# Expert stage written out step by step, with rows loaded once, normalised a tile ahead, and high first-layer weights copied to a fixed place

## The chip, the cores and the metric

One NeuronCore of a Trainium2 chip runs the whole program. The metric is device time in microseconds (us) of one execution; the median of several executions counts. The engines are named as the profile names them: PE (TensorE; PEld its weight loads), DVE (VectorE), ACT (ScalarE), POOL (GpSimd), SP (SyncE, which here only issues transfers).

## The reference, cut to what matters

A gated cross-attention layer is followed by a routed feed-forward layer, on 2 x 1024 tokens of width 256. Each token goes to one of 8 experts, the one with the largest router score. The code is about the second line below.

```python
x = x + tanh(g_xattn[0]) * cross_attention(layernorm(x), ctx, fside, Wq, Wk, Wv, Wo)
x = x + tanh(g_ffn[0]) * routed_ffn(layernorm(x), wr, br, w1, b1, w2, b2)

def routed_ffn(x, wr, br, w1, b1, w2, b2):       # w1: 8 x 256 x 1024, w2: 8 x 1024 x 256
    expert_id = argmax(x @ wr + br)
    h = gelu(x @ w1[e] + b1[e])                  # for every expert e
    y = h @ w2[e] + b2[e]
    return y of the token's own expert
```

## The kernel before

The attention stage takes tiles of 128 tokens. At its end each token's row (256 values, then its layer-norm scale and shift and its number) lies in `rowbuf`, a buffer in device memory, sorted by expert. A table stage on DVE then works out, for up to 23 tiles of 128 rows, which expert the tile belongs to (`etab`, and `qtab`, which holds several experts packed in one whole number) and where its rows begin (`rtab`).

The expert stage is a pipeline of 28 steps, written in the order of each engine's instructions by `fsteps`: steps 0 to 11 are written out, steps 12 to 19 are two rounds of a loop of four steps, steps 20 to 27 are written out again. In step s the engines work on different tiles:

- SP loads the rows of tile s+1 into `ra` (L479), and those of tile s-4 a second time into `rb`, both at a place read from `rtab` with `value_load`, an instruction pair that fetches a number from SBUF into a register.
- DVE normalises tile s into `xnf` (L1151). PE transposes tile s-1 (L870, two matmuls). ACT takes the high fp16 half of that out of PSUM into `fxh` (L687), DVE the low half into `fxl` (L1175).
- PE runs the first layer of tile s-2 (L895) and the second layer of tile s-4 (L907), in eight blocks, one for each 128 hidden units: six first-layer matmuls of 128 columns, then two second-layer ones of 512 and 256 columns. The six are high weight x `fxh`, high weight x `fxl` and low weight x `fxh`, for two halves of the width. First-layer weights are the stationary operand; their address depends on the tile's expert, so PE's sequencer computes it in a register (FUSED_REGOPS in the trace). The second layer's weights, the moving operand, have such an address too. PE fetches the packed experts with `value_load` once in four steps (L860).
- ACT applies GELU into `hid` (L697), DVE rounds it to fp16 as `hh` (L1184), POOL forms the rest `hl` (L574).
- DVE adds up the output of tile s-5 in three operations: `yb` (L1160), `yt` (L1167), `yo` (L1170), and POOL scatters `yo` to the output rows named in `ids` (L580). PE may start a second layer only when `yo` of two tiles before has left the PSUM bank.
- In steps 1 to 9 the last eight weight matrices are still being split: ACT makes the high half (L393), DVE the low half (L400), SP loads the next piece of 1 MB into `stage`.

Each engine does its share of step s in the order written, and waits on semaphores for the others.

Of the kernel before, what the change touches and what calls it, by code (L numbers as in the profile page):

```python
# [4 lines left out]
F32 = mybir.dt.float32  # L5
# [8 lines left out]
P = 128  # L14
# [3 lines left out]
def gated_cross_attention_then_routed_ffn(nc, x, ctx_in, ind, g_attn, g_ffn, wq, wk, wv, wo,  # L18
# [43 lines left out]
    FLAG = 5  # L62
    ctx = ExitStack()
    with ctx:
# [77 lines left out]
        ids = sb("ids", [P, 2, 1], I32)  # L142
# [12 lines left out]
        etab = sb("etab", [P, NT], I32)  # L155
# [7 lines left out]
        GROUP = 4  # L163
        DIGITS = GROUP + 2
        QP = -(-(NT + FLAG) // GROUP)
        assert NE ** DIGITS < 2 ** 24
        epad = sb("epad", [P, GROUP * QP + DIGITS], F32)
        qacc = sb("qacc", [P, 2, QP], F32)
        qtab = sb("qtab", [P, QP], I32)
        pad_rows = sb("pad_rows", [P, RW], F32)  # L170
# [18 lines left out]
        ra = sbi("ra", [P, 2, RW], F32)  # L189
        rb = sbi("rb", [P, 2, RW], F32)  # L190
# [6 lines left out]
        yb = sbi("yb", [P, D], F32)  # L197
        yt = sbi("yt", [P, D], F32)
        yo = sbi("yo", [P, 2, D], F32)
# [83 lines left out]
        ld_ra = [sem("ld_ra0"), sem("ld_ra1")]  # L283
        ld_rb = [sem("ld_rb0"), sem("ld_rb1")]
# [8 lines left out]
        f_y = sem("f_y")  # L293
        f_t1 = sem("f_t1")
        f_t2 = sem("f_t2")
        f_yo = sem("f_yo")
        f_id = sem("f_id")
        f_sc = [sem("f_sc0"), sem("f_sc1")]
# [3 lines left out]
        NCONSTS = 13  # L302
# [45 lines left out]
        def fhas(s, lag):  # L348
            return not isinstance(s, int) or 0 <= s - lag < NT
# [92 lines left out]
        def _(sp):  # L442
# [29 lines left out]
            def load_rows(t, buf, sems):  # L472
                r = sp.value_load(rtab[0:1, bass.ds(t, 1)], min_val=0, max_val=NE * CAP)
                if isinstance(t, int) and t == 0:
                    sp.wait_ge(padded, 16 * (PAD_SPLIT[1] + 1))
                    sp.wait_ge(pool_padded, 16 * (NE - PAD_SPLIT[1]))
                    for i in range(ROWS):
                        sp.wait_ge(row_free[i], 16 * (T // ROWS))
                sp.dma_start(buf, rowbuf[bass.ds(r, P), :]).then_inc(sems, 16)  # L479
            for t in range(FIRST):  # L480
                wait(sp, f_xn, t - 1)
                load_rows(t, ra[:, t % 2, :], ld_ra[t % 2])

            def fbody(s, quad):
                par = quad % 2
                if not isinstance(s, int) or FIRST <= s + 1 < NT:
                    wait(sp, f_xn, s)
                    load_rows(s + 1, ra[:, 1 - par, :], ld_ra[1 - par])
                if fhas(s, 4):
                    t = s - 4  # L490
                    wait(sp, f_yo, t - 1)
                    wait(sp, f_id, t - 1)
                    load_rows(t, rb[:, par, :], ld_rb[par])
                if isinstance(s, int) and s - 1 in AT_FSTEP and AT_FSTEP[s - 1] + 2 < NP:
                    load_piece(AT_FSTEP[s - 1] + 2)
            fsteps(sp, fbody)


        @block.gpsimd
        def _(pool):  # L500
# [13 lines left out]
            pool.memset(epad[:, :], 0.0).then_inc(consts, 1)  # L514
# [12 lines left out]
            pool.wait_ge(ids_set, ROWS)  # L527
            pool.memset(row[:, :, D + 3:D + 4], 0.0).then_inc(consts, 1)
# [39 lines left out]
            def fbody(s, quad):  # L568
                par = quad % 2
                if fhas(s, 2):  # L570
                    t = s - 2
                    pool.wait_ge(f_hh, t + 1)
                    wait(pool, f_y, t - 1)
                    pool.tensor_tensor(hl[:, par, :, :], hid[:, par, :, :], hh[:, par, :, :],  # L574
                                       ALU.subtract).then_inc(f_hl, 1)
                if fhas(s, 5):
                    pool.wait_ge(f_id, s - 5 + 1)
                    pool.wait_ge(f_yo, s - 5 + 1)
                    pool.sem_inc(passed, 1)
                    pool.indirect_dma_start(outf[:, :], bass.IndirectOffsetOnAxis(ids[:, 1 - par, :], 0),  # L580
                                            yo[:, 1 - par, :], None, bounds_check=NTOK - 1,
                                            oob_is_err=False).then_inc(f_sc[1 - par], 16)
            fsteps(pool, fbody)
            for i in range(2):
                pool.wait_ge(f_sc[i], 16 * ((NT + 1 - i) // 2))
# [3 lines left out]
        def _(act):  # L589
# [91 lines left out]
            def fbody(s, quad):  # L681
                par = quad % 2
# [6 lines left out]
                if fhas(s, 2):  # L689
                    t = s - 2  # L690
                    e = act.value_load(etab[0:1, bass.ds(t, 1)], min_val=0, max_val=NE - 1)
# [9 lines left out]
                if isinstance(s, int) and s in AT_FSTEP:  # L701
                    high_of_piece(AT_FSTEP[s])
            fsteps(act, fbody)


        @block.tensor
        def _(pe):
# [142 lines left out]
            packed = [None]  # L850
# [4 lines left out]
            def fbody(s, quad):  # L855
                par = quad % 2

                if quad == 0:
                    group = s // GROUP
                    packed[0] = pe.value_load(qtab[0:1, bass.ds(group, 1)], min_val=0,  # L860
                                              max_val=NE ** DIGITS - 1)

                def e_of(digit):
                    return packed[0] // NE ** digit % NE
                if fhas(s, 1):
                    t = s - 1
                    pe.wait_ge(f_xn, t + 1)
                    wait(pe, f_xl, t - 1)
                    for k in range(DK):
                        ins = pe.transpose(ps[1 - par][:, k * P:(k + 1) * P], xnf[:, 1 - par, k * P:(k + 1) * P],  # L870
                                           ident[:, :])
                    ins.then_inc(f_xt, 1)


                if fhas(s, 4):
                    t = s - 4
                    e_out = e_of(quad)
                    if isinstance(s, int) and s < FPEEL:
                        pe.wait_ge(w_lo, 2 * e_out + 2)
                    pe.wait_ge(f_hl, t + 1)  # L880
                    wait(pe, f_yo, t - 1)
                if fhas(s, 2):
                    t = s - 2
                    e_in = e_of(2 + quad)
                    if isinstance(s, int) and s < FPEEL:
                        pe.wait_ge(w_lo, 2 * e_in + 1)
                    pe.wait_ge(f_xl, t + 1)
                    wait(pe, f_ge, 2 * (t - 1))
                for c in range(FC):
                    if fhas(s, 2):  # L890
                        hb = ps[2 + 2 * par + c // (FC // 2)]
                        dst = hb[:, (c % (FC // 2)) * P:(c % (FC // 2) + 1) * P]
                        for k in range(DK):
                            for i, (q, r) in enumerate(((0, fxh), (0, fxl), (1, fxh))):
# [318 lines left out]
```

## Time and profile before

| | us |
|---|---|
| median of 3 runs (lowest to highest) | 364.64 (364.23 to 366.05) |
| the profiled execution's own time | 365.92 |
| its span, first to last instruction | 364.1 |
| expert stage, first transposes to the end of the span | 208.4 to 364.1 |
| PE busy in the span | 317.7 (87%) |
| DVE busy in the span | 262.5 (72%) |

The span is what the profile's views divide. A matmul's recorded duration covers its way through the array, so the distance between the starts of successive matmuls, not their duration, tells the pace of PE.

### The profile page before, as it was taken

To read this page: it belongs to the slowest core of one execution; us is meant where nothing else is said; L and a number is where in the kernel's file an instruction comes from. 1 tells how busy PE (TensorE), PEld (TensorE's weight loads), DVE (VectorE), ACT (ScalarE), POOL (GpSimd) and SP (SyncE) were. 2 spreads that over 40 slices of the span, in tenths; PEclk is the share of its full clock that TensorE was granted. 3 is DMA by queue.
4 is the path that set the end of the run, shared out by engine and by line. 5 is a ranking of instruction groups with operands and counts; after the bars stand their busy time and mean duration, and the time that the engine had idled before them with its cause. 6 is when DMAs were issued, how large, how long until landed. Compare 5 with 4: busy or idle time off the path is not lost.

```text
span 364.1 us, 9729 instructions
## 1 busy us (share of the span) xinstructions
PE 317.7 (87%) x2824; PEld 249.6 (69%) x2825; DVE 262.5 (72%) x727; ACT 218.2 (60%) x851; POOL 154.6 (42%) x135
## 2 busy tenths in 40 slices
PE   4998997989999999999882098999999989999980
PEld 3897764668788877878771086767767767777740
DVE  2799754789899999899856358999774665565742
ACT  1359478997979999899600177767434434534310
POOL 8052022234444455454413312455564544555652
PEclk9999999999999999999897589999999999999997
DMA  5940240331304141331405545486312121211110
GB/s 194 361 170 0 88 145 0 131 130 33 147 29 156 36 146 49 127 131 60 160 31 159 161 137 177 174 285 193 89 55 67 47 75 49 78 50 49 33 39 1
DMA packets 27825, 38.61 MB, mean 106 GB/s; under 512 B 3145, under 2 KB 23717, under 8 KB 27653
## 3 DMA queue, kind: packets, MB, share of 16 engines
q1 hardware_dynamic: 22245, 30.94, 26.1%
q0 software_dynamic: 2016, 4.63, 3.8%
q10 hardware_dynamic: 3520, 2.49, 2.4%
q8 instruction: 23, 0.38, 0.4%
q14 instruction: 21, 0.17, 0.1%
HBM read 32.62 MB, written 6.34 MB: 107 GB/s over the span
## 4 chain that ended last, share of the span: by engine, by line
PE 50%; DVE 27%; ACT 10%; issue 5%; DMA 3%; POOL 2%; SPq 1%; DVEq 0%; ACTq 0%; POOLq 0%
PE ps L895 19%; PE ps L907 16%; ACT WALL L637 6%; DVE ptl L1101 5%; DVE mx L1020 4%; DVE WALL L400 3%; PE ps L730 2%; PE ps L750 2%; PE ps L767 2%; PE ps L831 2%; PE ps L870 2%; ACT WALL L393 1%; DVE xn L1075 1%; PE ps L797 1%; DVE row L1037 1%
## 5 line engine op out<-in xcount | busy, mean ns | idle before, releaser
L895 PE MATMUL ps<-fxh,WALL 128*128 128x128 f16 x736 | 94.7, 222 | 2.1 <-issue 1.2
L697 ACT ACTIVATE hid<-ps,b1c 128x128 f32<-128x128 f32 x184 | 52.6, 369 | 63.4 <-PE ps L895 63.4
L637 ACT ACTIVATE WALL<-ps,nb 128x77 f32<-128x77 f32 x256 | 79.1, 363 | 13.6 <-DVE nb L1027 13.6
L895 PEld LDWEIGHTS ps<-fxh,WALL 128*128 x736 | 65.9, 99 | 26.1 <-issue 5.9
L574 POOL TENSOR_TENSOR hl<-hid,hh 128x1024 f16<-128x1024 f32 x23 | 50.2, 2181 | 75.9 <-DVE hh L1184 75.9
L895 PE MATMUL ps<-fxl,WALL 128*128 128x128 f16 x368 | 73.5, 221 | 0.0
L907 PE MATMUL ps<-WALL,hh 128*128 x184 | 69.3, 381 | 1.9 <-DVE yo L1170 1.8
L556 POOL TENSOR_TENSOR WALL<-WALL,rz 128x1232 f32<-128x1232 f32 x16 | 36.0, 2250 | 68.8 <-DVE rz L1088 68.8
L637 ACT ACTIVATION_READ_ACCUMULATOR WALL<-ps,nb 128x1 f32 x256 | 62.2, 244 | 0.0
L907 PE MATMUL ps<-WALL,hl 128*128 x184 | 49.8, 273 | 0.0
L797 PE MATMUL ps<-WALL,xth 128*128 128x462 f16 (+1 forms) x192 | 48.5, 336 | 0.4 <-ACT WALL L637 0.4
L831 PE MATMUL ps<-vwh,pth 128*128 128x256 f16 x160 | 43.9, 274 | 1.0 <-DVE row L1037 1.0
L831 PE MATMUL ps<-vwl,pth 128*128 128x256 f16 x160 | 43.8, 274 | 0.0
L1184 DVE CAST hh<-hid 128x1024 f16<-128x1024 f32 x23 | 15.9, 691 | 38.7 <-ACT hid L697 38.7
L831 PE MATMUL ps<-vwh,ptl 128*128 128x256 f16 x160 | 43.8, 273 | 0.0
L400 DVE SCALAR_TENSOR_TENSOR WALL<-stage,WALL 128x1024 f16<-128x1024 f32 (+1 forms) x22 | 38.8, 1764 | 0.0
L895 PEld LDWEIGHTS ps<-fxl,WALL 128*128 x368 | 36.4, 99 | 1.7
L393 ACT ACTIVATE WALL<-stage 128x2048 f16<-128x2048 f32 (+1 forms) x20 | 32.8, 1642 | 1.7 <-DMA stage<-in_L_ffn_w_dram 1.7
L797 PE MATMUL ps<-WALL,xtl 128*128 128x462 f16 (+1 forms) x96 | 32.3, 336 | 0.0
L1020 DVE TENSOR_REDUCE mx<-ps 128x6 f32<-128x462 f32 (+1 forms) x48 | 27.8, 580 | 1.4 <-PE ps L797 1.4
L1170 DVE SCALAR_TENSOR_TENSOR yo<-yt,gates,rb 128x256 f32<-128x256 f32 x23 | 26.9, 1172 | 0.8
L797 PEld LDWEIGHTS ps<-WALL,xth 128*128 128x128 f16 x192 | 18.7, 102 | 12.8 <-ACT WALL L637 1.3
(143 smaller groups left out, 582.5 us busy)
## 6 DMA issues: line engine op xcount, KB each, us to landing
stage<-in_L_ffn_w_dram SPq DMA_DIRECT2D x16, 1024.0 KB, 5.2
ra<-rowbuf SPq DMA_DIRECT2D x23, 130.0 KB
rb<-rowbuf SPq DMA_DIRECT2D x23, 130.0 KB, 2.1
WALL<-in_x_dram SPq DMA_DIRECT2D x4, 512.0 KB, 11.1
xr<-in_x_dram ACTq DMA_DIRECT2D x16, 128.0 KB, 2.0
WALL<-in_L_xattn_Wq_dram SPq DMA_DIRECT2D x1, 1024.0 KB, 10.1
WALL<-in_L_xattn_Wv_dram SPq DMA_DIRECT2D x1, 1024.0 KB, 10.9
WALL<-in_L_xattn_Wo_dram SPq DMA_DIRECT2D x1, 1024.0 KB, 11.9
```

The costliest lines, as they stand in the source:

```text
L393: nc.scalar.activation(hi, src, ACT.Copy, scale=(SC_W1, SC_W2)[p % 2]).then_inc(w_hi, 2 // parts)
L400: ins = nc.vector.scalar_tensor_tensor(lo, src, (SC_W1, SC_W2)[p % 2], hi, ALU.mult, ALU.subtract)
L556: pool.tensor_tensor(pv, pv, rz[:, par, :].unsqueeze(2).to_broadcast([P, H, KEYS]), ALU.mult).then_inc(s_nm, 1)
L574: pool.tensor_tensor(hl[:, par, :, :], hid[:, par, :, :], hh[:, par, :, :], ALU.subtract).then_inc(f_hl, 1)
L637: ins = act.activation(probs[:, par, h * KEYS:(h + 1) * KEYS], S[g][:, (h - h0) * KEYS:(h - h0 + 1) * KEYS], ACT.Exp, bias=nb[:, h:h + 1], ...
L697: ins = act.activation(hid[:, par, cc, :], ps[2 + 2 * par + g][:, c * P:(c + 1) * P], ACT.Gelu, bias=b1c[:, bass.ds(e * FC + cc, 1)], scal ...
L797: ins = pe.matmul(S[g][:, 0:nh * KEYS], l[:, k, xs], r[:, par, k, cols], start=(k == 0 and i == 0), stop=(k == DK - 1 and i == 2))
L831: ins = pe.matmul(O[:, 0:D], l[:, pb, c, :], r[:, pb, c, :], start=(c == 0 and i == 0), stop=(c == KC - 1 and i == 2))
L895: ins = pe.matmul(dst, part_of(e_in, q * WE + k * F + c * P, P), r[:, par, k, :], start=(k == 0 and i == 0), stop=(k == DK - 1 and i == 2))
L907: ins = pe.matmul(dst, l, part_of(e_out, at, n), start=(c == 0 and i == 0), stop=(c == FC - 1 and i == 1))
L1020: dve.tensor_reduce(mx[:, h0:h0 + nh], S[g][:, 0:nh * KEYS].rearrange("p (h k) -> p h k", k=KEYS), X_AXIS, ALU.max).then_inc(s_mx, 1)
L1170: dve.scalar_tensor_tensor(yo[:, other, :], yt[:, :], gates[:, 3:4], rb[:, other, 0:D], ALU.mult, ALU.add).then_inc(f_yo, 1)
```

## The change

All 28 steps are written out, for every engine. Each engine loads three packed numbers, eight experts each, into registers once (`experts`) and takes the expert of a tile from them; DVE builds these by a product with powers of 8 (`epow`, filled by eight new memsets of POOL at the start of the program) and a sum.

Rows are loaded once, three tiles ahead, into a ring of eight buffers `rr`. DVE normalises tile s+1 in step s (`normal`), adds the expert's bias row to the residual ahead of time, in place (`f_pre`), and then needs two operations instead of three for the output. Output buffers and id columns no longer come in twos. PE transposes tile s in step s, between the second-layer matmuls of blocks 6 and 7 (`turned`), waits for `hl` only after block 0 of the first layer, and for the GELU of two tiles before by halves. The last tile's `hh` and `hl` are made by DVE alone, in halves.

From tile 10 on SP copies the expert's high first-layer weights (512 KB) inside SBUF into `w1c`, one of two fixed places, a step ahead; PE reads them there at an address known when the program is built. The low first-layer weights and those of the second layer keep their computed address.

```diff
-        def fsteps(eng, body):
-            for s in range(FPEEL):
-                body(s, s % GROUP)
-            with eng.Fori(FPEEL // GROUP, NT // GROUP) as q:
-                for r in range(GROUP):
-                    body(GROUP * q + r, r)
-            for s in range(NT - NT % GROUP, NT + FLAG):
-                body(s, s % GROUP)
+        def fsteps(body):
+            for s in range(NT + FLAG):
+                body(s, s % 2)
+        def experts(eng):
+            regs = [eng.value_load(qtab[0:1, q:q + 1], min_val=0, max_val=NE ** DIGITS - 1) for q in range(QP)]
+            return lambda t: regs[t // DIGITS] // NE ** (t % DIGITS) % NE
...
+            for i in range(ROWS):
+                sp.wait_ge(row_free[i], 16 * (T // ROWS))
+            sp.wait_ge(padded, 16 * (PAD_SPLIT[1] + 1))
+            sp.wait_ge(pool_padded, 16 * (NE - PAD_SPLIT[1]))
+            def load_rows(t):
+                r = sp.value_load(rtab[0:1, t:t + 1], min_val=0, max_val=NE * CAP)
+                sp.dma_start(rr[:, t % RING, :], rowbuf[bass.ds(r, P), :]).then_inc(ld_r[t % SEMS], 16)
+            for t in range(AHEAD):
+                load_rows(t)
...
+            def copy_high(t):
+                if t < FPEEL:
+                    sp.wait_ge(w_hi, 2 * (2 * expert(t) + 1))
+                wait(sp, f_h, 2 * (t - 1) if t >= COPIED + 2 else 0)
+                sp.dma_start(w1c[:, t % 2, :], wflat[:, 0:(NE - 1) * EXP + WE][:, bass.ds(expert(t) * EXP, WE)])                    .then_inc(w_cp[t % 2], 16)
+            def fbody(s, par):
+                if s + AHEAD < NT:
+                    sp.wait_ge(f_xn, s + 1)
+                    wait(sp, f_yo, s + AHEAD - RING + 1)
+                    load_rows(s + AHEAD)
+                if s - 1 in AT_FSTEP and AT_FSTEP[s - 1] + 2 < NP:
                     load_piece(AT_FSTEP[s - 1] + 2)
+                if COPIED <= s < NT:
+                    copy_high(s)
...
+            for d in range(DIGITS):
+                pool.memset(epow[:, :, d:d + 1], float(NE ** d)).then_inc(consts, 1)
...
+            def turned(t, k):
+                if k == 0:
                     pe.wait_ge(f_xn, t + 1)
                     wait(pe, f_xl, t - 1)
+                ins = pe.transpose(ps[t % 2][:, k * P:(k + 1) * P], xnf[:, t % 2, k * P:(k + 1) * P], ident[:, :])
...
+                    if s - 2 >= COPIED:
+                        pe.wait_ge(w_cp[par], 16 * ((s - COPIED) // 2))
+                    pe.wait_ge(f_xl, s - 2 + 1)
                 for c in range(FC):
+                    half, low = c // (FC // 2), c % (FC // 2)
                     if fhas(s, 2):
+                        t = s - 2
+                        if low == 0:
+                            wait(pe, f_ge, 2 * (t - 2) + half + 1)
...
+                            high = w1c[:, par, at:at + P] if t >= COPIED else part_of(e_in, at, P)
+                            low_part = part_of(e_in, WE + at, P)
+                            for i, (w, r) in enumerate(((high, fxh), (high, fxl), (low_part, fxh))):
+                                ins = pe.matmul(dst, w, r[:, par, k, :],
                                                 start=(k == 0 and i == 0), stop=(k == DK - 1 and i == 2))
...
+                        if t < NT - 1:
+                            if c == 0:
+                                pe.wait_ge(f_hl, t + 1)
+                        elif low == 0:
+                            pe.wait_ge(f_last, half + 1)
...
+                    if fhas(s, 0) and fhas(s, 2) and c in (6, 7):
+                        turned(s, c - 6)
...
             def fbody(s, par):
                 if fhas(s, 5):
+                    t = s - 5
+                    dve.wait_ge(f_pre, t + 1)
+                    wait(dve, f_sc[t % OUTS], 16 * (t // OUTS))
                     dve.wait_ge(f_y, t + 1)
...
+                    dve.scalar_tensor_tensor(rr[:, t % RING, 0:D], y[:, D:2 * D], gate_s[:, :],
+                                             rr[:, t % RING, 0:D], ALU.mult, ALU.add).then_inc(f_t1, 1)
                     dve.wait_ge(f_t1, t + 1)
+                    dve.scalar_tensor_tensor(yo[:, t % OUTS, :], y[:, 0:D], gate_s[:, :],
+                                             rr[:, t % RING, 0:D], ALU.mult, ALU.add).then_inc(f_yo, 1)
...
                     low_of_piece(AT_FSTEP[s - 1])
...
+                    dve.scalar_tensor_tensor(r[:, 0:D],
+                                             b2t[:, :, :].rearrange("p e d -> p (e d)")[:, bass.ds(expert(t) * D, D)],
+                                             gates[:, 3:4], r[:, 0:D], ALU.mult, ALU.add).then_inc(f_pre, 1)
+                    dve.tensor_copy(ids[:, t, :], r[:, D + 2:D + 3]).then_inc(f_id, 1)
+                if s + 1 < NT:
+                    normal(s + 1)
+                if 0 <= s - 2 < NT - 1:
                     t = s - 2
                     dve.wait_ge(f_ge, 2 * (t + 1))
                     wait(dve, f_y, t - 1)
                     dve.tensor_copy(hh[:, par, :, :], hid[:, par, :, :]).then_inc(f_hh, 1)
+                elif s - 2 == NT - 1:
+                    t = s - 2
+                    wait(dve, f_y, t - 1)
+                    for half in range(2):
+                        c = slice(half * FC // 2, (half + 1) * FC // 2)
+                        dve.wait_ge(f_ge, 2 * t + half + 1)
+                        dve.tensor_copy(hh[:, par, c, :], hid[:, par, c, :]).then_inc(f_hh, 1)
+                        dve.wait_ge(f_hh, t + half + 1)
+                        dve.tensor_tensor(hl[:, par, c, :], hid[:, par, c, :], hh[:, par, c, :],
+                                          ALU.subtract).then_inc(f_last, 1)
```

## Rows read from the trace of the kernel before

**Rows 1.** The chain of waits from 195 us on, its shares by line.

```profile
by line: PE ps L895 40.7%; PE ps L907 33.3%; issue 4.9%; PE ps L870 3.2%; ACT hid L697 1.4%; SPq L468 1.4%; DMA ra<-rowbuf 1.2%; DVE yo L1170 1.2%; DMA out_dram<-yo,ids 1.2%; DMA rowbuf<-pad_rows 1.2%; DVE yt L1167 0.7%; POOL out_dram L580 
```

**Rows 2.** The same chain in time, steps 17 to 19: start, us, what.

```profile
300.87 0.58 PE ps L895 x6
...
302.01 0.34 PE ps L895 x6
...
302.67 0.34 PE ps L895 x6
...
306.63 0.22 PE ps L870 x2
306.85 0.39 PE ps L895 x6
...
312.47 0.39 PE ps L895 x6
```

**Rows 3.** The chain again: steps 3, 4 and 12, and before step 24.

```profile
214.97 4.27 PE ps L895 x48
...
220.52 0.61 PE ps L895 x6
...
270.06 0.60 PE ps L895 x6
...
341.58 0.57 issue
```

**Rows 4.** Line L895: address operations of PE sequencer, ns min/median/max.

```profile
L895 PEldq FUSED_REGOPS  x736: 46/46/168, 210.2 to 347.2; - x184
```

**Rows 5.** DVE in order of time, step 6: start, us, what.

```profile
234.03 0.69 DVE L1184 CAST hh<-hid 128x1024 f16<-128x1024 f32 x1
...
235.87 1.44 DVE L1170 SCALAR_TENSOR_TENSOR yo<-yt,gates,rb 128x256 f32<-128x256 f32 x1
...
237.57 2.27 DVE L400 SCALAR_TENSOR_TENSOR WALL<-stage,WALL 128x2048 f16<-128x2048 f32 x1
239.77 0.68 DVE L1184 CAST hh<-hid 128x1024 f16<-128x1024 f32 x1
```

**Rows 6.** Costliest groups on the page: count, busy us, mean ns, idle before.

```profile
L574 POOL TENSOR_TENSOR hl<-hid,hh 128x1024 f16<-128x1024 f32 x23 | 50.2, 2181 | 75.9 <-DVE hh L1184 75.9
```

**Rows 7.** PE in order of time, second layer of the last two tiles.

```profile
347.54 0.61 PE L907 MATMUL ps<-WALL,hh 128*128 x2
...
352.33 0.39 PE L907 MATMUL ps<-WALL,hh 128*128 x1 [1.79 <-DVE yo L1170]
...
354.72 0.38 PE L907 MATMUL ps<-WALL,hh 128*128 x1
```

**Rows 8.** DVE in order of time, at the end.

```profile
348.89 0.69 DVE L1184 CAST hh<-hid 128x1024 f16<-128x1024 f32 x1 [3.14 <-ACT hid L697]
...
350.64 1.44 DVE L1170 SCALAR_TENSOR_TENSOR yo<-yt,gates,rb 128x256 f32<-128x256 f32 x1
...
354.18 0.15 DVE L1165 CAST ids<-rb 128x1 int32<-128x1 f32 x1 [1.46 <-DMA out_dram<-yo,ids]
...
356.80 0.49 DVE L1170 SCALAR_TENSOR_TENSOR yo<-yt,gates,rb 128x256 f32<-128x256 f32 x1
```

**Rows 9.** The chain in order of time, before the first rows arrive.

```profile
206.20 0.28 SPq L473
...
206.92 2.14 DMA ra<-rowbuf
```

**Rows 10.** All engines in order of time, start of the program.

```profile
4.19 0.10 POOL L528 MEMSET row<- 128x4 f32 x1
...
4.35 0.78 PE L718 MATMUL ps<-ident,stage 77*128 77x77 f32 x4 [4.35 <-POOL row L528]
```

**Rows 11.** Transfers by line: count, KB each, median us to landing.

```profile
stage<-in_L_ffn_w_dram SPq DMA_DIRECT2D x16, 1024.0 KB, 5.2
...
rb<-rowbuf SPq DMA_DIRECT2D x23, 130.0 KB, 2.1
```

More of the change, by code:

```diff
@@ L282, in gated_cross_attention_then_routed_ffn @@
         n_ok = sem("n_ok")
-        ld_ra = [sem("ld_ra0"), sem("ld_ra1")]
-        ld_rb = [sem("ld_rb0"), sem("ld_rb1")]
+        ld_r = [sem(f"ld_r{i}") for i in range(SEMS)]
         f_xn = sem("f_xn")
@@ L470, in _ @@
             sp.wait_ge(rows_ok, 1)
[L472 to L494, printed above, removed]
+            for i in range(ROWS):
+                sp.wait_ge(row_free[i], 16 * (T // ROWS))
@@ L679, in _, with fbody @@
             act.wait_ge(tabs_ok, 1)
-            def fbody(s, quad):
-                par = quad % 2
+            expert = experts(act)
+            def fbody(s, par):
                 if fhas(s, 1):
@@ L690, in fbody @@
                     t = s - 2
-                    e = act.value_load(etab[0:1, bass.ds(t, 1)], min_val=0, max_val=NE - 1)
+                    e = expert(t)
                     wait(act, f_hl, t - 1)
@@ L849, in _ @@
             pe.wait_ge(tabs_ok, 1)
-            packed = [None]
+            expert = experts(pe)
             def part_of(e, at, n):
                 return wflat[:, at:at + (NE - 1) * EXP + n][:, bass.ds(e * EXP, n)]
[L855 to L866, printed above, removed]
+            def turned(t, k):
+                if k == 0:
@@ new lines, in _, with normal @@
+            link(dve.tensor_tensor(packs, epad[:, :, :], epow[:, :, :], ALU.mult))
+            link(dve.tensor_reduce(qsum[:, :], packs, X_AXIS, ALU.add))
+            dve.tensor_copy(qtab[:, :], qsum[:, :]).then_inc(tabs_ok, 1)
+            dve.tensor_scalar(gate_s[:, :], gates[:, 3:4], 1.0 / SC_W2, None, ALU.mult)
+            dve.wait_ge(tabs_ok, 1)
+            expert = experts(dve)
+            def normal(t):
+                r = rr[:, t % RING, :]
+                wait(dve, f_xt, t - 1)
+                dve.wait_ge(ld_r[t % SEMS], 16 * (t // SEMS + 1))
+                dve.tensor_scalar(xnf[:, t % 2, :], r[:, 0:D], r[:, D:D + 1], r[:, D + 1:D + 2],
+                                  ALU.mult, ALU.add).then_inc(f_xn, 1)
@@ L1153, in fbody @@
+            def fbody(s, par):
                 if fhas(s, 5):
-                    t, other = s - 5, 1 - par
-                    e = dve.value_load(etab[0:1, bass.ds(t, 1)], min_val=0, max_val=NE - 1)
+                    t = s - 5
+                    dve.wait_ge(f_pre, t + 1)
+                    wait(dve, f_sc[t % OUTS], 16 * (t // OUTS))
                     dve.wait_ge(f_y, t + 1)
-                    if isinstance(s, int) and t == 0:
-                        dve.wait_ge(ld_b2, 16)
-                    wait(dve, f_yo, t)
@@ L1166, in fbody @@
[L1166 to L1171 removed]
+                    y = ps[6 + t % 2]
```

150 lines of the change are left out of this document (66 added, 84 removed).

## The prediction, made before the changed kernel was run

> **What bounds the kernel now.** I read the chain of waits first, restricted to the time after the attention stage. The two matmul lines of the expert stage, L895 and L907, hold 74% of it, and "issue", time in which an engine waits for nothing the profile shows, another 4.9% [rows 1]. So PE sets this stage, and DVE, ACT and the transfers do not, apart from its two ends. The reader is to see that PE is not held by another engine but still loses time.
>
> Where it loses it shows in the chain in order of time. In the middle of a step a block (six first-layer matmuls, two second-layer ones) takes 302.67 - 302.01 = 0.66 us. Eight of them and the transposes (0.22) make 5.50 us, which I take as the floor of a step. But step 17 takes 306.85 - 300.87 = 5.98, step 18 takes 312.47 - 306.85 = 5.62 [rows 2]. The excess sits in the first block: its six first-layer matmuls take 0.58 or 0.39 where the later ones take 0.34 [rows 2].
>
> Why it cannot be made up is told by step 3, which has no second layer. Its 48 matmuls take 4.27 us, 0.53 a block, though six of them need only 0.34 [rows 3, 2]. What is left to set this pace is the sequencer: each block there has four address computations (736 over 23 tiles and eight blocks) [rows 4], so one of them costs with its surroundings about 0.53 / 4 = 0.133 us. Its recorded 46 ns is only a part. A full block has a fifth, for the second layer: 5 x 0.133 = 0.67, as much as the array needs (0.66). The sequencer therefore never gets ahead, and what it does at a step's start (waits, experts, every fourth step a `value_load`) is paid in full. The fetch alone is 0.57 us of "issue" before step 24 [rows 3].
>
> **The change part by part.** The whole is cut at four starts of PE: step 4 at 220.52, step 12 at 270.06 [rows 3], the second layer of tile 21 (step 25) at 347.54, and the last one at 352.33 [rows 7].
>
> *Start of the program.* Eight new memsets stand on POOL's queue ahead of the one (L528) that PE waits for with its first matmul. At the recorded 0.10 for such a small one [rows 10] they cost at most 0.8; at least nothing, if what follows PE has slack. I take the middle: -0.4.
>
> *First rows.* SP's `value_load` for tile 0 now stands behind the waits for the padding, not ahead of them. From the start of such a fetch to its transfer takes 206.92 - 206.20 = 0.72 [rows 9], of which some 0.1 is paid now too. No other work covers it: DVE, PE and ACT all stand waiting for these rows. -0.6.
>
> *Steps 2 and 3.* The same blocks, without the fetch ahead of step 4: +0.6 [rows 3]. The three `value_load`s that each engine now does at once fall into the wait for the rows.
>
> *Steps 4 to 11*, now 270.06 - 220.52 = 49.54, 6.19 each. Tiles before the tenth keep five address computations a block. What goes is the fetch (steps 8 and 12), the loop's entry, and some of the waits at the head of a step. Without these, PE should take the mean of steps 17 and 18, 5.80 [rows 2]. DVE is the second limit here: up to step 9 it works without a break, from one `hh` to the next in 239.77 - 234.03 = 5.74 [rows 5]. It keeps as many operations. The new order changes which of them collides with POOL's `hl`: now `yo` takes 1.44 [rows 5] instead of 0.49 at the end, where POOL is idle [rows 8], a loss of 0.95. Afterwards the output operations read PSUM and finish sooner, so the low half of the weights (2.27) [rows 5] starts inside `hl` (2.18) [rows 6] and loses about as much, while the bias operation behind it runs free. So 5.74 to 5.9 for DVE, and 5.95 a step for both with some jitter: 47.6, +1.9. Bounds: 0 if DVE loses what PE wins; 49.54 - 8 x 5.74 = +3.6 if all goes well.
>
> The row shows an operation with two SBUF inputs three times as long beside POOL's [rows 5, 8]. The Trainium skill, SBUF — State Buffer, section "SBUF: two separate sides", says that such an operation and a GpSimd operation that reads SBUF exclude each other for a whole instruction. By that rule the low half starts only when `hl` is done, and I estimate a DVE cycle of 6.1 and 1 us less gain than in my sum.
>
> *Steps 12 to 24*, now 347.54 - 270.06 = 77.48. Two of five address computations of a block go, as the high weights lie at a fixed place: 3 x 0.133 = 0.40, well under the 0.66 of the array. The sequencer gains up to 0.26 a block, 2 us a step, and pays the head of the next step, under 0.7, out of that. Then a step is 5.50, and the last two, without transposes, 5.28: 11 x 5.50 + 2 x 5.28 = 71.1, +6.4. Lower bound: the address work is not what held the first block, only the fetches go, and steps stay at 5.80: 75.0, +2.5. I take the upper end, since steps 3 and 18 both point to the sequencer.
>
> What must arrive in time is the copy. The new wait stands on PE's queue ahead of a whole step. The copy is issued when the first layer of step s ends and is needed at the start of step s+2, one step later. Transfers of 130 KB land after 2.1 us, of 1024 KB after 5.2 [rows 11]; by a straight line 512 KB lands after 3.4. Ends: 2.1 and 5.2, both under 5.5. So it costs nothing; if it needed 6.5, a step would take (6.5 + 5.3) / 2 = 5.9, as there are two places. SP has one row load and its fetch ahead of it, about 1.1, done before the copy may go.
>
> *The end.* Now the last `hh` starts at 348.89, 1.35 after step 25 began; the output of tile 20 stands behind it on DVE and frees PSUM only at 350.64 + 1.44, so PE idles until 352.33 [rows 7, 8]. Afterwards DVE does half an `hh` (0.35), half an `hl` and two output operations (0.42 each). Half an `hl` on DVE is not in the trace; between a 256-wide operation (0.49) [rows 8] and half of POOL's (1.09) [rows 6] I take 0.65. The first half's pair runs partly ahead of it and delays it by some 0.2. So PE starts 3.7 after step 25 instead of 4.79: +1.1. Then the last output: now PE's last matmul ends at 354.72 + 0.38 = 355.10, and `yo` at 356.80 + 0.49 = 357.29 [rows 7, 8], because tile 21's `ids` stood waiting until 354.18 for the scatter of tile 19 [rows 8]. With four output buffers that wait goes, and two operations remain after PE: about 1.0 instead of 2.19, +1.2. Together +2.3, between +1.5 and +2.6. The scatter and what follows it stay.
>
> **Sum.** -0.4 - 0.6 + 0.6 + 1.9 + 6.4 + 2.3 = 10.2 us. Against the profiled span, 364.1 becomes 353.9; its own time 365.92 becomes 355.7. The median of the runs shown lies 1.3 under the profiled one, so 364.64 becomes 354.4.
>
> **Rivals.** *The array, not the sequencer, holds the step*: copying gives nothing beyond the lost fetches, steps 12 to 24 stay at 5.80 and the sum is 3.9 less, 358.3. For it speaks that array and sequencer need nearly the same (0.66 and 0.67); against it, that the loss is in the first block alone.
>
> *DVE takes over in steps 4 to 9*: both the low half and the bias operation collide with `hl`, the cycle is 5.74 + 0.95 = 6.7, and six steps cost 4.5 more than my 5.95: 358.9. Against it: the bias operation stands behind the low half, which outlasts `hl`.
>
> *Early steps reach DVE's 5.74 and the start costs nothing*: 1.7 + 0.4 better, 352.3.
>
> *Slower: the copy comes late.* PE then waits at the head of each copied step, and steps take (landing + 5.3) / 2. It eats the whole gain when these reach 6.24, at a landing of 7.2 us; at 8, steps of 6.65 make 86.5 instead of 71.1, and the time 369.8. Against it: even 1024 KB lands in 5.2 [rows 11], and row loads and scatters are the only other traffic then. For it: no copy from SBUF to SBUF is in the trace.
>
> **Chances.** Forecast 0.55 (own range 353 to 356.5), array holds 0.17, DVE takes over 0.12, better early steps 0.08, late copy 0.05, something that cancels the gain to nothing 0.03. The range from 351.8 to 359.6 takes in the first four and leaves out 0.08, and some of each case's spread. Half a per cent (1.8 us) is what a measurement can tell from no change: faster 0.91, same 0.04, slower 0.05.
>
> **What would show it.** In the profile after: about a quarter fewer address computations on L895's successor (13 tiles x 16 gone of 736); from step 12 on, steps of 5.5 with equal blocks, the first included, and no "issue" between them; steps 4 to 9 at 5.9 with DVE full; no wait of PE on the copy, its landing near 3.4; the first row transfer 0.6 later; PE's idle before the last second layer near 0.8 instead of 1.79. It is wrong if steps 12 to 24 stay at 5.8, if PE waits for `w1c`, or if DVE's cycle in steps 4 to 9 goes over 6.2.

## The result, and the profile after

The changed kernel takes 353.23 us (median, 352.85 to 355.52) against 364.55 for the kernel before in the same comparison: a ratio of 0.9691, interval 0.9648 to 0.9733. The forecast was 354.4, in a range of 351.8 to 359.6. The profiled execution took 355.52, with a span of 353.8; it is the longest of the runs shown, so it is compared with the profiled execution of before by stretches. From the first matmul of step 2 to the end of the span it is 142.3 instead of 153.8, 11.5 less; the medians differ by 11.3.

| stretch (PE) | before | after | gain | forecast |
|---|---|---|---|---|
| padding landed to first matmul of step 2 | 4.65 | 5.31 | -0.66 | -0.6 |
| steps 2 and 3 | 10.23 | 9.53 | +0.70 | +0.6 |
| steps 4 to 11 | 49.54 | 47.26 | +2.28 | +1.9 |
| steps 12 to 24 | 77.48 | 70.83 | +6.65 | +6.4 |
| second layer of step 25 to that of step 26 | 4.79 | 3.76 | +1.03 | +1.1 |
| PE's last matmul ended to `yo` ended | 2.19 | 1.14 | +1.05 | +1.2 |

The stretches of after come from its first matmuls of step 2 (211.43), step 4 (220.96) and step 12 (268.22) and from the rows below; those of before are in the prediction, except the start of its step 2, 210.29, and the landing of its padding, 205.64. The rows at 347.54 and 339.05 each begin with the last matmul of step 24, 0.22 ahead of step 25; in the gains this cancels.

In both executions PE, which had waited for its rows, begins step 2 at the lower of its two clock levels, granted 0.5 (1.2 GHz, not 2.4): until 216.97 here, until 212.79 before. That does not show in the gain of steps 2 and 3. At the lower clock step 2 took 5.52 and step 3 then 4.01, together 9.53; in the run with the row fetch first (below), where the lower clock ended at 211.81, they took 4.72 and 4.75, together 9.47.

The chain of waits from 195 us on, its shares by line: the two matmul lines hold 69% where they held 74% [rows 1], and the load of a piece, over which the chain now runs in steps 4 and 5, has 3.8%. PE does not stand still for that load: the two steps take 5.82 and 6.01, like those behind them.

```profile
by line: PE ps L901 35.9%; PE ps L916 33.0%; issue 5.1%; DMA stage<-in_L_ffn_w_dram 3.8%; PE ps L869 2.9%; DVE WALL L403 1.6%; SPq L471 1.5%; DMA rowbuf<-pad_rows 1.4%; DMA rr<-rowbuf 1.3%; ACT hid L707 1.1%; PE ps L791 0.6%; POOL out_dram 
```

The same chain in order of time, steps 17 to 19, the first six matmuls of each step and of one later block:

```profile
301.38 0.34 PE ps L901 x6
...
302.04 0.34 PE ps L901 x6
...
306.87 0.34 PE ps L901 x6
...
312.37 0.33 PE ps L901 x6
```

The first block takes 0.34 like the others; before it took 0.58 and 0.39 [rows 2]. From 301.38 to 306.87 is 5.49, then 5.50. There is no "issue" between the steps. In the eleven steps 12 to 22 all are 5.50.

Lines L901 and `w1c`: the address operations of PE's sequencer (736 in [rows 4]), and the landing of the copies.

```profile
L901 PEldq FUSED_REGOPS  x528: 46/46/166, 211.3 to 337.5; - x176
...
DMA to landing us min/median/max: 2.9/3.0/4.4
```

208 of 736 address operations are gone, 13 tiles x 16. Copies land after 3.0 us, the latest after 4.4; PE waits for none of them.

DVE in order of time, step 6, to be read beside [rows 5]:

```profile
235.49 0.68 DVE L1200 CAST hh<-hid 128x1024 f16<-128x1024 f32 x1
...
236.60 0.48 DVE L1174 SCALAR_TENSOR_TENSOR yo<-ps,gate_s,rr 128x256 f32<-128x256 f32 x1
...
237.34 3.19 DVE L403 SCALAR_TENSOR_TENSOR WALL<-stage,WALL 128x2048 f16<-128x2048 f32 x1
...
241.47 0.68 DVE L1200 CAST hh<-hid 128x1024 f16<-128x1024 f32 x1
```

POOL in order of time, step 6 and a later step:

```profile
236.25 2.13 POOL L582 TENSOR_TENSOR hl<-hid,hh 128x1024 f16<-128x1024 f32 x1 [3.61 <-DVE hh L1200]
238.54 2.89 POOL L589 DMA_INDIRECT out_dram<-yo,ids  x1 [0.15 <-issue]
...
294.32 1.00 POOL L589 DMA_INDIRECT out_dram<-yo,ids  x1 [0.15 <-issue]
```

`yo` is back at 0.48; the low half now starts inside `hl` and takes 3.19 instead of 2.27. The cycle is 5.98 here, and DVE looks full. That look is tested below.

The end, PE and then DVE in order of time, beside [rows 7] and [rows 8]:

```profile
339.05 0.59 PE L916 MATMUL ps<-WALL,hh 128*128 x2
...
342.81 0.39 PE L916 MATMUL ps<-WALL,hh 128*128 x1 [0.78 <-DVE yo L1174]
...
345.20 0.38 PE L916 MATMUL ps<-WALL,hh 128*128 x1
```

```profile
339.46 0.50 DVE L1207 CAST hh<-hid 128x512 f16<-128x512 f32 x1 [2.72 <-PE ps L916]
340.00 0.69 DVE L1209 TENSOR_TENSOR hl<-hid,hh 128x512 f16<-128x512 f32 x1
...
342.19 0.48 DVE L1174 SCALAR_TENSOR_TENSOR yo<-ps,gate_s,rr 128x256 f32<-128x256 f32 x1
...
346.24 0.48 DVE L1174 SCALAR_TENSOR_TENSOR yo<-ps,gate_s,rr 128x256 f32<-128x256 f32 x1
```

PE idles 0.78 instead of 1.79, and nothing waits for a scatter any more.

### The profile page after: what moved, and what is told of

It reads as the page before. It is cut to its first block, busy times and chain, and to the rows that moved or that the text cites. A ratio compares the mean times of both kernels' runs of the same rounds, so it can differ in the third digit from the quotient of the medians.

```text
span 353.8 us, 9138 instructions
## 1 busy us (share of the span) xinstructions
PE 313.1 (89%) x2824; PEld 250.3 (71%) x2824; DVE 260.1 (74%) x726; ACT 217.6 (62%) x851; POOL 158.8 (45%) x142
## 4 chain that ended last, share of the span: by engine, by line
PE 44%; DVE 30%; ACT 10%; issue 5%; DMA 5%; SPq 2%; POOL 2%; DVEq 0%; ACTq 0%; POOLq 0%
PE ps L901 16%; PE ps L916 15%; ACT WALL L646 6%; DVE ptl L1112 5%; DVE mx L1031 5%; DVE WALL L403 4%; PE ps L841 2%; DMA WALL<-in_L_xattn_Wk_dram 2%; PE ps L777 2%; DMA stage<-in_L_ffn_w_dram 2%; ACT WALL L396 2%; DVE xn L1086 1%; PE ps L807 1%; PE ps L869 1%; DVE row L1048 1%
## 5 line engine op out<-in xcount | busy, mean ns | idle before, releaser
L901 PE MATMUL ps<-fxh,WALL 128*128 128x128 f16 x528 | 82.2, 225 | 0.5 <-DVE fxl L1181 0.3
L582 POOL TENSOR_TENSOR hl<-hid,hh 128x1024 f16<-128x1024 f32 x22 | 46.7, 2125 | 59.0 <-DVE hh L1200 59.0
L901 PEld LDWEIGHTS ps<-fxh,WALL 128*128 x528 | 50.0, 101 | 9.9 <-issue 3.3
L403 DVE SCALAR_TENSOR_TENSOR WALL<-stage,WALL 128x1024 f16<-128x1024 f32 (+1 forms) x22 | 43.5, 1977 | 0.0
L901 PE MATMUL ps<-fxl,w1c 128*128 128x128 f16 x208 | 40.2, 219 | 0.0
L901 PE MATMUL ps<-fxh,w1c 128*128 128x128 f16 x208 | 40.2, 219 | 0.0
L1200 DVE CAST hh<-hid 128x1024 f16<-128x1024 f32 x22 | 15.1, 688 | 28.5 <-ACT hid L707 28.5
L589 POOL DMA_INDIRECT out_dram<-yo,ids x23 | 30.3, 1318 | 8.5 <-issue 5.1
L901 PE MATMUL ps<-fxl,WALL 128*128 128x128 f16 x160 | 33.3, 228 | 0.0
```

The lines of the kernel that those rows point to most:

```text
L403: ins = nc.vector.scalar_tensor_tensor(lo, src, (SC_W1, SC_W2)[p % 2], hi, ALU.mult, ALU.subtract)
L901: ins = pe.matmul(dst, w, r[:, par, k, :], start=(k == 0 and i == 0), stop=(k == DK - 1 and i == 2))
```

## The experiments

The theory: in the expert stage PE's sequencer, with five address computations a block, keeps pace with the array and no more, so whatever it does at the head of a step is paid; with three it runs ahead, and the head is hidden. Rivals: the array holds the step; DVE holds the early steps; the copy gives nothing that the removed fetches do not. In all of them "mean of steps 12 to 22" is from first matmul to first matmul, divided by 11: 5.99 before, 5.50 after.

**Without the copy.** One constant changed.

```diff
-    COPIED = 10
+    COPIED = NT
```

> The changed kernel without the copies: every tile's high first-layer weights keep the computed address, everything else stays. Theory 1 (PE's sequencer has no slack while each block has five address computations, so whatever it does at the head of a step is paid; the copy gives it slack): steps 12 to 24 go from 5.50 back to about 5.8, 13 x 0.3 = 3.9 us, time 357.1, with a first block longer than the others. Theory 2 (the gain of these steps comes from the removed fetches, the loop and the earlier normalisation; the array sets 5.5): steps stay at 5.5, time 353.2 within 0.5.

355.28 us, ratio 0.9742 (0.9699 to 0.9784). The mean of steps 12 to 22 is 5.63: neither 5.80 nor 5.50. The chain, first blocks of three steps and a later one:

```profile
294.22 0.33 PE ps L901 x6
...
296.87 0.34 PE ps L901 x6
...
299.77 0.34 PE ps L901 x6
...
305.42 0.34 PE ps L901 x6
```

The steps are 5.55 and 5.65, with a few hundredths lost here and there; no first block is longer than the others, although theory 1 expected that. So the copy by itself is worth 0.13 a step, 1.7 us over thirteen, of the 6.65 of this stretch. The larger part came from elsewhere, and the next runs look for it.

**Copying the low weights as well** (1 MB a tile, into the buffers of the pieces, free by then).

```diff
-                            high = w1c[:, par, at:at + P] if t >= COPIED else part_of(e_in, at, P)
-                            low_part = part_of(e_in, WE + at, P)
+                            high = w1both[:, par, at:at + P] if t >= COPIED else part_of(e_in, at, P)
+                            low_part = w1both[:, par, WE + at:WE + at + P] if t >= COPIED else part_of(e_in, WE + at, P)
```

> The changed kernel with the low first-layer weights copied as well (1024 KB a tile, into the stage buffer, which is free by then): one address computation a block is left. Theory 1: the array holds the step already, so nothing more is won: 5.50 a step, 353.2 within 0.5; the transfer lands after 4.2 us by the slope from 130 KB (2.1) to 512 KB (3.0), which is still ahead of its need. Rival (the copy is near its limit and the doubled one is late): with a landing of 6 us a step takes (6 + 5.3) / 2 = 5.65, 13 x 0.15 = 2 us more, and PE is seen waiting for it.

354.74 us, ratio 0.9697 (0.9663 to 0.9731); steps of 5.50, as with three computations a block: 5.50 is the array's. One step, 15, took 6.36: PE stood waiting for the next copy, which had been issued at 283.84.

```profile
289.56 0.69 issue
290.26 0.50 PE ps L901 x6
```

Of that copy 15 of its 16 parts had landed by 288.33 and the last at 290.17, 6.3 us after the issue, where it usually takes 4.8. This is the rival of the late copy, in one step of thirteen, at twice the size.

**One and three extra fetches a step** (copy kept), ahead of PE's wait for the copy in steps 12 to 24; `range(3)` in the second kernel.

```diff
                     if s - 2 >= COPIED:
                         pe.wait_ge(w_cp[par], 16 * ((s - COPIED) // 2))
+                        for _ in range(1):
+                            pe.value_load(qtab[0:1, 0:1], min_val=0, max_val=NE ** DIGITS - 1)
```

> The changed kernel with one more register fetch (not used) on PE at the head of each of steps 12 to 24, about 0.6 us of its sequencer each. Theory 1: the sequencer is about 1.2 us ahead of the array there, so the fetch is hidden: steps 5.50, span 353.8. Theory 2 (no slack): 13 x 0.57 = 7.4 us more, span 361.

> As the run with one more fetch, with three at the head of each of steps 12 to 24, about 1.9 us of PE's sequencer. Theory 1: more than the lead of some 1.2 us, so about 0.7 us a step comes through: steps 6.2, span 363. Theory 2 (no slack): 13 x 1.9 = 25 us more, span 378.

One fetch: 355.63 us (one run); steps 13 to 22 are 5.50, the fetch is hidden. Only the first two cost something, where the sequencer has no lead yet: step 11, at whose end the first stands, takes 6.78 instead of 5.76, and step 12 takes 5.76 instead of 5.50. Three: 367.18 us (one run), from step 13 to 22 steps of 6.16 to 6.28, and 7.97 for step 11. Step 12 takes 7.93, but not by its fetches alone: after PE had stood idle for 2.05 us, its clock was granted at 0.5 (1.2 GHz) from 270.71 to 274.12, and blocks took 1.28 there instead of 0.66. The step in the view by stretch; the third number from the end, 0.78, is the granted clock:

```profile
269.11:277.04 7.93, 7.57 (x66) 5.60 (x67) 2.39 (x5) 1.80 (x7) 2.71 (x2) 0.78 0.12 33
```

The chain of the run with one fetch and of that with three, at the heads of two steps:

```profile
295.99 0.34 PE ps L903 x6
...
301.49 0.33 PE ps L903 x6
```

```profile
295.39 0.36 issue
295.76 0.62 PE ps L903 x6
...
301.59 0.36 issue
301.95 0.58 PE ps L903 x6
```

With a lead a fetch costs nothing, until three of them use the lead up; then "issue" is back between the steps [rows 3], and the first block takes the 0.6 of the kernel before [rows 2, 3]. From step 13 on the array has the same load and the full clock in both runs, so it is the sequencer that is seen here.

**The kernel before, its loop written out**, fetches kept.

```diff
-            for s in range(FPEEL):
-                body(s, s % GROUP)
-            with eng.Fori(FPEEL // GROUP, NT // GROUP) as q:
-                for r in range(GROUP):
-                    body(GROUP * q + r, r)
-            for s in range(NT - NT % GROUP, NT + FLAG):
+            for s in range(NT + FLAG):
```

> The kernel before, with its loop over steps 12 to 23 written out and nothing else changed (PE still fetches the packed experts every fourth step). Theory A, the fetches and the work at a step's head are what steps 12 to 24 lost beyond the copy: only the loop's entry and its three turns go, at most 0.3 us each, so about 1 us less than before (363.6), and steps 12 to 23 keep a mean near 5.9. Theory B, the loop itself (addresses worked out from the step's register, the turns) cost the 0.36 us a step: steps go to 5.62 and the time to 360.5.

363.02 us, ratio 0.9947 (0.9923 to 0.9970). Steps without a fetch keep a mean of 5.81, those with one take 6.27 to 6.41; the mean of steps 12 to 22 is 5.91. Gained are 0.56 in step 11 and 0.78 in step 15, the loop's entry and first turn. Theory A, then. The chain at a fetch:

```profile
290.47 0.16 issue
290.63 0.41 PE ps L865 x2
291.04 0.19 issue
291.23 0.60 PE ps L890 x6
```

**Transposes back at the head** (without the copy).

```diff
-                if fhas(s, 0) and not fhas(s, 2):
+                if fhas(s, 0):
                     for k in range(DK):
                         turned(s, k)
...
-                    if fhas(s, 0) and fhas(s, 2) and c in (6, 7):
-                        turned(s, c - 6)
```

> The changed kernel without its copy of high weights, and with PE's two transposes back at the head of each step. Without the copy but with the transposes behind blocks 6 and 7 a step of the middle took 5.62 us. If it is the place of the transposes (ahead of the first block, with their wait) that cost the kernel before its 0.18 us in a step without a fetch, steps go back to 5.80 and the time to 357.5. If the place costs nothing, since the sequencer does the same work either way, steps stay at 5.62 and the time at 355.3.

366.34 us, ratio 1.0029 (1.0002 to 1.0057), which neither theory expected. Steps 12 to 22 stay at 5.60: there the place costs nothing. The loss is in steps 3 to 9, five of which take 7.36 to 8.02. PE's waits between 218 and 268 us:

```profile
PE ps L869 <- DVE xnf L1159: 6.7, 4, 3.1
```

These waits are 6.7 of the 10.4 us that steps 3 to 9 lose against the run without the copy. The 8.02 of step 4 is not a wait: behind the longest one, in which PE stood idle for 3.05 us, its clock was granted at 0.5 from 222.28 to 229.10.

In DVE's new order the normalisation stands behind the low half of the weights (in the kernel before it stood ahead of it). Transposes at the head ask for it too early; behind blocks 6 and 7 they come 4.8 to 4.9 us later and find it ready. The two moves belong together: without the second, the time is 11 us above that of the run without the copy.

**Waits back at the head** (without the copy; transposes left where the change puts them).

```diff
+                    if s - 4 < NT - 1:
+                        pe.wait_ge(f_hl, s - 4 + 1)
                     wait(pe, f_yo, s - 4 - 1)
...
                     pe.wait_ge(f_xl, s - 2 + 1)
+                    wait(pe, f_ge, 2 * (s - 3))
...
-                        if low == 0:
-                            wait(pe, f_ge, 2 * (t - 2) + half + 1)
```

> The changed kernel without its copy of high weights, and with PE's waits for hl and for both halves of the GELU back at the head of the step, as in the kernel before; the transposes stay behind blocks 6 and 7. Each is long satisfied when PE comes to it. Without the move a step of the middle takes 5.62 us, and the unrolled kernel before took 5.81 in a step without a fetch. Theory A, what PE's sequencer does at the head is paid in full: one more wait instruction, about 0.12 us by their spacing in the trace, and steps of 5.73 to 5.81. Theory B, satisfied waits are free: 5.62.

358.23 us (one run); the mean of steps 12 to 22 is 5.75. First blocks, by the chain:

```profile
296.70 0.43 PE ps L902 x6
...
302.44 0.41 PE ps L902 x6
```

Each of these steps has one more wait instruction on PE's queue (three instead of two, as up to two semaphores share one), and it is 0.12 longer, although nothing is waited for. In steps 4 to 11 the moved waits fit into the instructions that are there, and the mean stays at 5.92. Theory A.

**The waits for split weights in all steps** (without the copy). `w_lo` counts the pieces whose low half is made.

```diff
-                    if s < FPEEL:
-                        pe.wait_ge(w_lo, 2 * e_out + 2)
+                    pe.wait_ge(w_lo, 2 * e_out + 2)
...
-                    if s < FPEEL:
-                        pe.wait_ge(w_lo, 2 * e_in + 1)
+                    pe.wait_ge(w_lo, 2 * e_in + 1)
```

> The changed kernel without its copy of high weights, and with PE's two waits for the split weights (on w_lo, against a number worked out from the tile's expert) kept in all steps instead of the first twelve. From step 12 on they are long satisfied. They bring three more instructions to the head of a step. Theory A, PE's sequencer holds every step that has five address computations a block, and steps 4 to 11 are longer than those of the middle by these waits alone: steps 12 to 22 go from 5.62 to 5.92, the time from 355.3 to 358.9. Theory B, steps 4 to 11 are longer because weights are still loaded and split beside them: steps 12 to 22 stay at 5.62.

360.63 us (one run); the mean of steps 12 to 22 is 5.94. First blocks:

```profile
291.54 0.60 PE ps L899 x6
...
297.44 0.57 PE ps L899 x6
```

The steps of the middle have become those of the start (5.91 in the changed kernel) by these two satisfied waits alone, with no weights being split beside them. Theory A.

**DVE relieved in steps 1 to 9**: half of each low piece is made, the rest set to zero.

```diff
+            nc.vector.memset(lo[:, n:], 0.0)
+            hi, lo, src = (v[:, 0:n] for v in (hi, lo, src))
...
-                    low_of_piece(AT_FSTEP[s - 1])
+                    low_half(AT_FSTEP[s - 1])
```

> The changed kernel, but in steps 1 to 9 DVE makes only half of each low weight piece and fills the other half with zeros (that half of the low weights is left out, so the output is not the reference's); DVE's cycle then needs about 1.2 us less. If DVE's own work is the bound of steps 4 to 9 and PE's sequencer the close second, these steps go from 5.93 to 5.8 and the time falls by 0.8 us. If PE's sequencer already holds them, they stay at 5.9; if DVE alone does, they fall to 5.62, as the steps of the middle without the copy did, and the time by 1.9 us.

354.28 us (one run); steps 4 to 9 are 5.84 to 5.97, a mean of 5.91, the same as in the changed kernel. DVE in order of time, step 6:

```profile
234.42 0.42 DVE L1189 TENSOR_TENSOR fxl<-ps,fxh 128x256 f16<-128x256 f32 x1 [0.47 <-ACT fxh L705]
...
235.30 1.16 DVE L414 SCALAR_TENSOR_TENSOR WALL<-stage,WALL 128x1024 f16<-128x1024 f32 x1
...
238.34 0.69 DVE L1208 CAST hh<-hid 128x1024 f16<-128x1024 f32 x1 [0.87 <-ACT hid L715]
```

DVE now idles 1.3 us in a cycle, and PE goes no faster. A full DVE was not the bound; with the run before, PE's sequencer was.

**The row fetch ahead of the padding's waits**, for tile 0.

```diff
-            for i in range(ROWS):
-                sp.wait_ge(row_free[i], 16 * (T // ROWS))
-            sp.wait_ge(padded, 16 * (PAD_SPLIT[1] + 1))
-            sp.wait_ge(pool_padded, 16 * (NE - PAD_SPLIT[1]))
...
                 r = sp.value_load(rtab[0:1, t:t + 1], min_val=0, max_val=NE * CAP)
+                if t == 0:
+                    for i in range(ROWS):
+                        sp.wait_ge(row_free[i], 16 * (T // ROWS))
+                    sp.wait_ge(padded, 16 * (PAD_SPLIT[1] + 1))
+                    sp.wait_ge(pool_padded, 16 * (NE - PAD_SPLIT[1]))
```

> The changed kernel, but SP fetches the first tile's row number ahead of its waits for the padding, as the kernel before did. If the fetch behind the waits is what made the first row transfer start 0.7 us later after the padding landed, the gap from the landing to the transfer goes from 0.9 us back to about 0.15 and the time falls by 0.7 us, to 352.5. If something else covers those rows (the tables, or the experts' fetches), the gap closes but nothing is won: 353.2.

352.78 us, ratio 0.9679 (0.9649 to 0.9710). The chain of this run, and then that of the changed kernel, from the padding's transfer on:

```profile
201.79 2.14 DMA rowbuf<-pad_rows
204.21 0.36 SPq L482
...
208.63 3.99 PE ps L901 x42
```

```profile
203.85 2.27 DMA rowbuf<-pad_rows
206.26 0.28 SPq L481
...
207.01 0.36 SPq L482
...
211.43 4.66 PE ps L901 x42
```

From the landing to the transfer 0.28 instead of 0.89, and to the first matmul 4.7 instead of 5.31. The gain of 0.6 is in the trace; the medians differ by 0.45, which their intervals do not separate.

**The last tile like the others**, `hh` in one piece by DVE, `hl` by POOL.

```diff
-                if 0 <= s - 2 < NT - 1:
+                if 0 <= s - 2 < NT:
```

> The changed kernel, but the hidden units of the last tile are rounded by DVE in one piece and their rest is made by POOL, as for the other tiles. In the changed kernel the last second layer starts 3.55 us after the one before. If the halves on DVE are what shortened this wait: one hh of 0.55, then POOL's hl of 1.06 or more with nothing beside it, both ahead of the first block, so the last second layer starts about 0.7 us later (4.2 to 4.3 after the one before) and the time grows by as much. If only the other changes at the end (the output's operations, the bias added ahead) count, it stays at 3.55.

354.53 us (one run). PE, second layer of the last tile:

```profile
337.32 0.38 PE L916 MATMUL ps<-WALL,hh 128*128 x1
...
341.83 0.39 PE L916 MATMUL ps<-WALL,hh 128*128 x1 [1.53 <-POOL hl L582]
```

4.51 between the two second layers instead of 3.76, and PE waits for `hl` of POOL, not for `yo`. The halves on DVE bring 0.75 of the 1.03.

**A version with three edits**: the row fetch first, as above, the copy from tile 8 on, and on ACT the high half of a piece ahead of the GELU:

```diff
-    COPIED = 10
+    COPIED = 8
...
+                if s - 1 in AT_FSTEP:
+                    high_of_piece(AT_FSTEP[s - 1])
...
-                if s in AT_FSTEP:
-                    high_of_piece(AT_FSTEP[s])
```

> The changed kernel with three edits: the first row number fetched ahead of the waits for the padding (0.7 us), the copy of high weights from tile 8 on instead of tile 10 (two more steps at 5.50 instead of 5.9: 0.6 us), and ACT's high half of a loaded piece put behind the rounding of the next step's rows, so that its wait for the piece no longer holds those (up to 0.5 us in steps 4 and 5). Sum 1.8 us: 351.4. If DVE's low half, which waits for that high half, then ends its cycle later, steps 4 to 9 grow from 5.95 to 6.1 and only 0.9 is left: 352.3.

352.68 us, ratio 0.9670 (0.9638 to 0.9702). Steps 10 and 11 take 5.59 and 5.50 instead of 6.06 and 5.76; steps 4 to 9 stay at 5.91, since the sequencer holds them and not ACT. The trace shows two gains, 0.6 at the start (landing to transfer 0.28 instead of 0.89) and 0.7 in steps 10 and 11; the medians of four and six runs cannot tell this version from the changed kernel.

## Why the prediction came out, and which terms were mis-sized

**Start.** The 0.4 for the memsets was mis-sized; they cost nothing that the trace shows. PE's second group of matmuls, which in the kernel before waited for a transfer, starts at 6.00 instead of 5.99. The kernel after and then the kernel before, start of the program:

```profile
4.18 0.32 POOL L536 MEMSET epow<- 128x3 f32 x8
...
4.58 0.77 PE L728 MATMUL ps<-ident,stage 77*128 77x77 f32 x4 [4.58 <-POOL row L537]
6.00 1.39 PE L740 MATMUL ps<-stage,WALL 128*128 128x154 f32 x4 [0.65 <-DVE stage L939]
```

```profile
5.99 1.37 PE L730 MATMUL ps<-stage,WALL 128*128 128x154 f32 x4 [0.86 <-DMA WALL<-in_L_xattn_Wk_dram]
```

The eight take 0.32 together, not 0.10 each, and PE's first matmul starts 0.23 later than in the kernel before [rows 10]; the wait for the transfer had room for that. The times of the expert stage's start could not tell: the kernel before and its unrolled form are the same up to step 2 and reach its first matmul at 210.29 and 208.14. The row fetch cost 0.66 against 0.6, and the run with the fetch first shows it to be the cause.

**Steps 4 to 11.** The forecast of 5.95 a step met 5.91, but one of its two reasons failed, and that the number was met is in part luck. DVE was called "the second limit", with a cycle of 5.74 to 5.9. The new collision came as foreseen, and `hh` follows `hh` after 5.95 to 5.98; but DVE relieved of half its low pieces leaves PE where it was. What holds these steps are the two waits on `w_lo` against a register's value: in the middle of the stage steps take 5.94 with them and 5.63 without. The prediction put these steps at the 5.80 of steps that have no such waits and added DVE's jitter for the rest; the runs make it 5.63 and 0.3 for the waits. So the rival "DVE takes over" was weighed on the wrong engine.

The rule cited there, of the Trainium skill, SBUF — State Buffer, section "SBUF: two separate sides", describes the collision well: the low half begins at 237.34, `hl` ends at 238.38, and the low half ends 2.15 later, about its time in the kernel before (2.27 [rows 5]). The cycle came out at 5.98 against the 6.1 estimated by that rule, and its price here was nothing, as DVE was not the bound. The same section says that a transfer issued by GpSimd cannot get its descriptors written while DVE runs an operation in a two-port mode. The trace shows the same delay beside an operation with two SBUF inputs: a scatter begun inside the low half took 2.89 and ended 0.9 after it, against 1.00 without. All four begun inside one took 2.86 to 2.89, and in the run with half pieces four took 1.90 to 1.95, each ending 0.9 after DVE's operation.

**Steps 12 to 24.** 6.65 against 6.4, and the mechanism stood: address operations fewer, blocks equal, no "issue", the copy in time. The mis-sized term is the lower bound, "the address work is not what held the first block, only the fetches go, and steps stay at 5.80", and with it the rival "the array holds" at 5.80 and 358.3. Without the copy, steps are 5.63, not 5.80. So the forecast put 3.9 us on the copy (75.0 against 71.1), where removing it from the changed kernel costs these steps 1.7. Two things were mis-sized:

- An address computation was put at 0.53 / 4 = 0.133. In the runs without the copy the address operations of PE's queue start 0.124 apart (in the run without the copy, step 17, at 293.922, 294.047 and 294.171). Five make 0.62, under the 0.66 of the array, so the sequencer does win 0.04 a block, 0.3 a step, and works off part of the head from that.
- The moved waits were costed at nothing in these steps. They take one instruction from the head, 0.12 a step.

Of the 0.49 that a step lost, the runs name, in the order in which they undo the change: the loop 0.08 (5.99 to 5.91), the fetches 0.10 (to the 5.81 of a step without one), 0.06 that no run separates (to 5.75), the waits 0.12 (to 5.63), the copy 0.13 (to 5.50). These shares hold in this order only. With the copy in place an extra fetch in every step is free, so the copy is the stronger of two remedies for one bottleneck; how much it would have given on the kernel before, alone, was not tried.

**The copy's landing.** 3.0, at most 4.4, against an estimate of 3.4, in time as forecast. The rival of a late copy came true once at 1 MB, where it cost one step 0.86.

**The end.** 1.03 and 1.05 against 1.1 and 1.2. Half an `hl` on DVE takes 0.69 against an estimate of 0.65.

## What to carry to other kernels

When matmuls take their addresses from registers, count what PE's sequencer has to do in a block against what the array needs, and read the distance between those operations in the trace, not their 46 ns. Where the two are nearly equal, every satisfied wait and every fetch at the head of a step is paid; look for whatever gives the sequencer a lead, and expect several such remedies to overlap. An engine without a gap in its row is not thereby the bound: take work away from it and see whether the next one moves.

## What the runs showed of the hardware that was not expected

- The sequencer's lead is limited. Three fetches lengthened step 11, where there is no lead, by 2.2 us (7.97 against 5.76), and each step from 13 to 22 by 0.7, so at most 1.5 us were hidden there. It may be 1.3: the first load in step 11 is recorded with 0.78, later ones with 0.30, and in step 14 the three run from 287.47 to 289.47. By the count of operations, with 2 x 0.124 less in each of eight blocks and 0.3 to spare, it would have been all of it.
- A wait that is already satisfied costs PE's sequencer 0.12 us when it needs an instruction of its own, and nothing when it rides along with another (two semaphores to one instruction). Two waits against a value from a register cost 0.3 a step.
- A copy from SBUF to SBUF lands in 3.0 us for 512 KB and in 4.8 for 1 MB, where 1 MB from memory takes 5.2 [rows 11]. Its last part can come late: 4.4 and 6.3 at worst.
